# Transposed scores between the two scores of a unit, in four slots of the period

## The diff under test

`score` gets the tile's number `s` as an argument and issues one tile at a time. In the slots whose place in the period is 44, 46, 49 or 52, the second score is issued after `trans`, so that the order on TensorE is score, transposed, transposed, score. In all other slots it is as before. The slots are 124, 126, 129, 132 and so on each 80 slots, up to 692, eight times four. In the first seven periods the scores in them are those of `a1` groups, and the transposed scores are those of units 5 and 7 of the last `a0` group (slots 44 and 46: 256 and 128 columns wide) and of units 2 and 5 of `ca` (slots 49 and 52: 512 columns). In the last period they meet other groups. Nothing changes on the other engines.

```diff
+LATE = (44, 46, 49, 52)
...
-                def score(g, j):
+                def score(g, j, s):
                     c, pair = j // 2, j % 2
                     kw, _ = width(g, c)
-                    if j == 0:
+                    if j == 0 and s == 0:
...
-                    for s in range(2):
-                        h, tile = 2 * pair + s, 2 * (8 * g.n + j) + s
-                        if tile >= 2:
-                            pe.wait_ge(sem("max"), tile - 1)
...
+                    h, tile = 2 * pair + s, 2 * (8 * g.n + j) + s
+                    if tile >= 2:
+                        pe.wait_ge(sem("max"), tile - 1)
...
+                    late = G in UNIT and G % S in LATE
                     if G in UNIT:
-                        score(*UNIT[G])
+                        score(*UNIT[G], 0)
+                        if not late:
+                            score(*UNIT[G], 1)
                     turn_over(G)
                     keep_warm(G)
                     if G in TRANS:
                         trans(*TRANS[G])
+                    if late:
+                        score(*UNIT[G], 1)
                     few_rows(G)
```

More of the change, by code:

```diff
@@ L518, in score @@
                             pe.wait_ge(sem("qkc"), 96 * (g.mix + 1))
-                    for s in range(2):
-                        h, tile = 2 * pair + s, 2 * (8 * g.n + j) + s
-                        if tile >= 2:
-                            pe.wait_ge(sem("max"), tile - 1)
[L523 to L527, removed]
+                    h, tile = 2 * pair + s, 2 * (8 * g.n + j) + s
+                    if tile >= 2:
+                        pe.wait_ge(sem("max"), tile - 1)
+                    if main(g):
+                        lhsT, rhs = qs[32 * h:32 * h + 32, g.gr, ch(c)], kp[32 * h:32 * h + 32, g.gr, 0:kw]
+                    else:
+                        lhsT, rhs = qc[0:96, h, ch(c)], kc[0:96, h, 0:kw]
+                    mm(SCO + s, slice(0, kw), lhsT, rhs, True, True).then_inc(sem("score"), 1)
                 def max_rows(g):
```

## What the kernel has to compute

```python
def _L0_attn_ref(x, ...):                     # 16 heads of 8, causal
    ...
    scores = jnp.einsum('bhqd,bhkd->bhqk', q, k) / jnp.sqrt(jnp.float32(HEAD_DIM))
    scores = jnp.where(causal[None, None], scores, -jnp.inf)
    attn = jax.nn.softmax(scores, axis=-1)
    out = jnp.einsum('bhqk,bhkd->bhqd', attn, v)
    ...
def _L1_attn_ref(hidden_states, ...):         # 16 heads of 8, then two attentions with 4 heads of 32
    ...
x = x + _L0_attn_ref(xn, ...) + _L0_ffn_ref(xn, ...)
xn = _layernorm(x, axis=-1)
x = x + _L1_attn_ref(xn, ...) + _L1_ffn_ref(xn, ...)
```

## The kernel as it stood

| what | value |
|---|---|
| median of 3 runs | 1731.88 us (1725.42 to 1732.21) |
| the profiled execution | 1729.47 us, span 1727.3 us |
| TensorE busy | 1521.0 us (88% of the span) |
| VectorE busy | 1181.1 us (68%) |
| ScalarE busy | 1051.0 us (61%) |
| GpSimd busy | 790.9 us (46%) |
| mean granted TensorE clock | 0.958 |
| share of TensorE in the chain that ended last | 62% (VectorE 14%, ScalarE 9%) |

### Profiler output for the unedited kernel

How to read it: one execution, slowest core, us unless ns; L and a number is a source line. 1 busy time by engine, 2 the same in 40 slices (tenths; PEclk the granted TensorE clock), 3 DMA queues, 4 the chain that set the end, 5 groups by cost and what they waited for, 6 DMA issues and landing times.

```text
span 1727.3 us, 33661 instructions
## 1 busy us (share of the span) xinstructions
PE 1521.0 (88%) x11497; PEld 652.7 (38%) x11497; DVE 1181.1 (68%) x3135; ACT 1051.0 (61%) x2322; POOL 790.9 (46%) x725
## 2 busy tenths in 40 slices
PE   3587898999899999999899999999899999889878
PEld 1353452245333543345333533345333533232232
DVE  7454578557985789667886788567976677477422
ACT  2372475667657765677567765677667765636542
POOL 5246345534645455354654565354644461501120
PEclk9998799999999999999999999999999999989877
DMA  7652551236212631146213621244213620201010
GB/s 283 205 153 74 157 142 30 67 99 177 64 40 80 166 96 50 63 114 162 64 41 93 183 73 47 71 140 129 65 51 95 181 69 7 62 13 38 0 37 7
DMA packets 138872, 159.32 MB, mean 92 GB/s; under 512 B 15744, under 2 KB 100304, under 8 KB 137808
## 3 DMA queue, kind: packets, MB, share of 16 engines
q1 hardware_dynamic: 134608, 148.79, 29.8%
q0 software_dynamic: 4096, 8.40, 1.7%
HBM read 115.96 MB, written 40.85 MB: 91 GB/s over the span
## 4 chain that ended last, share of the span: by engine, by line
PE 62%; DVE 14%; ACT 9%; issue 6%; DMA 4%; SPq 3%; POOL 2%; ACTq 0%; DVEq 0%; POOLq 0%
PE banks L466 59%; DVE negmax L891 7%; ACT probs L1235 3%; ACT hm L1304 3%; DMA qkc<-relm 2%; POOL xslots L1430 1%; DVE h L1116 1%; ACT L1235 1%; PE banks L743 1%; SPq L1592 1%; PE banks L696 1%; DVE h L1111 1%; DVE r_b L1141 1%; ACT h L1353 1%; POOL yg L1445 0%
## 5 line engine op out<-in xcount | busy, mean ns | idle before, releaser
L1235 ACT ACTIVATE probs<-banks 128x512 f32<-128x512 f32 (+3 forms) x1216 | 581.8, 535 | 380.1 <-PE banks L466 375.6
L891 DVE TENSOR_REDUCE negmax<-banks 128x1 f16<-128x512 f32 x768 | 492.2, 685 | 142.0 <-PE banks L466 139.0
L887 DVE CUSTOM_DVE_ANT_0 scr<-banks,mask_row 128x384 bf16<-128x384 f32 (+3 forms) x512 | 230.1, 487 | 148.7 <-PE banks L466 146.6
L466 PE MATMUL banks<-kp,qs 32*128 32x512 f16 (+3 forms) x1024 | 242.0, 357 | 55.1 <-DVE negmax L891 23.4
L466 PE MATMUL banks<-probs,vp 128*32 128x512 f32 (+3 forms) x2048 | 240.8, 544 | 0.5 <-POOL probs L1408 0.5
L466 PE MATMUL banks<-qs,kp 32*128 32x512 f16 (+3 forms) x1024 | 212.2, 351 | 16.6 <-ACT probs L1235 12.0
L1496 POOL TENSOR_TENSOR h_lo<-h,h_hi 128x512 f16<-128x512 f32 x96 | 112.8, 1191 | 223.5 <-ACT h_hi L1347 134.0
L1436 POOL TENSOR_TENSOR hl<-hm,hh 128x512 f16<-128x512 f32 x120 | 139.8, 1166 | 155.4 <-DVE hh L1058 155.4
L1304 ACT ACTIVATE hm<-banks,wt 128x128 f32<-128x128 f32 x480 | 137.8, 375 | 68.3 <-PE banks L466 67.9
L466 PE MATMUL banks<-qkc 97*128 97x512 f16 (+1 forms) x512 | 167.8, 400 | 9.9 <-DVE negmax L891 3.0
L466 PEld LDWEIGHTS banks<-kp,qs 32*128 32x128 f16 x1024 | 65.2, 92 | 259.7 <-DVE negmax L891 100.6
(11 more groups left out here) (217 smaller groups left out, 2439.0 us busy)
## 6 DMA issues: line engine op xcount, KB each, us to landing
wt<-wexp SPq DMA_DIRECT2D x120, 258.0 KB, 3.1
wt<-wexp SPq DMA_DIRECT2D x120, 256.0 KB, 3.4
qkc<-relm SPq DMA_DIRECT2D x96, 128.0 KB, 3.4
qs<-relq SPq DMA_DIRECT2D x64, 128.0 KB, 2.6
kp<-relk SPq DMA_DIRECT2D x64, 128.0 KB, 2.9
relm<-halves SPq DMA_DIRECT2D x32, 256.0 KB, 2.2
xg<-xslots SPq DMA_DIRECT2D x24, 256.0 KB, 3.0
yslots<-yv SPq DMA_DIRECT2D x24, 256.0 KB, 3.7
```

Source lines behind the costliest of these rows:

```text
L466: return nc.tensor.matmul(psum[rows_, bank, cols_], lhsT, rhs, start=start, stop=stop)
L887: v.tensor_tensor_reduce(scr[:, s, 0:kw], psum[:, SCO + s, 0:kw], mask_row[:, T - kw:T], -1.0, 3e38, ALU.add, ALU.min, negmax[:, g.n % 2, ...
L891: v.tensor_reduce(negmax[:, g.n % 2, NC * h + c:NC * h + c + 1], psum[:, SCO + s, 0:kw], AX.X, ALU.max, negate=True).then_inc(sem("max"), 1)
L1235: a.activation(keys(g, c)[:, 2 * pair + s, q0:T], psum[:, TRA + s, q0:T], ACT.Exp, scale=SCALE[main(g)]).then_inc(sem("exp"), 1)
```

## Timing with the edit

About level: a run takes 0.34% less time than it did.

| | before | after |
|---|---|---|
| median of 20 runs each | 1728.92 us | 1721.95 us |
| span of the profiled execution | 1727.3 us | 1719.9 us |
| TensorE busy | 1521.0 us | 1519.0 us |
| VectorE busy | 1181.1 us | 1177.2 us |
| TensorE in the chain that ended last | 62% (VectorE 14%) | 65% (VectorE 12%) |

The ratio is 0.9966 with a 95% interval of 0.995 to 0.9981: the change makes the kernel faster by 5.9 us of 1729 (3.3 to 8.6 us). The two medians differ by 7.0 us, which lies in that interval. The change is inside the 0.5% that was called "within", and it is clear of noise.

The account below looks back on a forecast made before the run. TensorE was taken as the bound, often stopping for VectorE. Savings of 1.0 us a period, less slot 52's lost share, left 0.65 us; over seven and a half periods about 5 us, from 1731.88 to 1727 us, range 1717 to 1737 us.

Parts of the forecast that it names:

- within: Whole kernel: outcome class of a time within 0.5% of the kernel before, given a chance of 0.61.
- Step 1: Slots 44 and 46: the transposed pair moved into TensorE's gap between the two scores saves 0.2 us and 0.1 us.
- Step 2: Slot 49: filling TensorE's gap saves 0.35 us, which passes on because VectorE waits 0.55 us for the next score.
- the rival of the prediction: Transposed pair waits for ScalarE, holding second score and VectorE 0.3 us in 30 slots: about 1741 us; over 0.5% slower: 0.14.
- Step 3: Slot 52: the 0.35 us saved is lost, since the next scores wait 0.37 us for VectorE, which runs without pause.

## Afterwards

### Why the prediction was right in its amount and wrong in its way

The prediction was 1727 us, about 5 us saved, in a range from 1717 to 1737 us; measured were 1722 us, by the ratio of the runs 5.9 us saved (3.3 to 8.6). The amount and the direction hold. The path does not.

**The main cause.** The gain shown comes from a small VectorE operation that stands until a GpSimd operation beside it ends. In slot 46 the transposed scores now start 0.59 us earlier against the rest. ScalarE takes the exponentials 0.39 us earlier, and with it GpSimd its causal mask, its gathers and then a subtraction of 1.16 us. VectorE's operation on 32 numbers a row, which stands until that subtraction ends, takes 0.45 us instead of 0.83 us; the row maxima and the scores of the next slot follow 0.33 us earlier. Four slots later VectorE is ahead of GpSimd's next long sum instead of behind it: the first of four small operations no longer stands, the next two are not held up by the sum, only the fourth stands, and by slot 54 the kernel is 0.67 us ahead. With that subtraction put one slot earlier and TensorE's order left as it was, the kernel gained the same 0.67 us a period and timed 0.9969; with both, 0.67 us again and not twice that. The Trainium skill, "SBUF — State Buffer", section "SBUF: two separate sides", says that VectorE and GpSimd share a pair of SBUF ports as an exclusive lock: whichever starts first, a GpSimd operation or a VectorE operation in a two-port mode or with two SBUF inputs (this one only against a GpSimd operation that reads SBUF), has it for its whole instruction. The trace agrees: the ends lie 0.04 to 0.05 us apart in slot 48, and an operation of slot 52 with two SBUF inputs that takes 0.18 us free took 1.11 us when it came 0.21 us behind GpSimd's, while a row sum with one input took 0.19 us beside it.

**Step 1, the gap in slots 44 and 46: wrong.** The prediction gave 0.2 and 0.1 us to TensorE for the transposed pair moved into the 0.60 us between the two scores. It measured 0.00 us. The row that it rested on already said so: the pair and the second score both started at 822.97. Products on 32 rows of the array run side by side, so the pair behind the score had taken no time of its own. The Trainium skill, "TensorE: Matmul & The Clock Gate", section "Part 3: Packing small matmuls — row/col tiling", says that products in different groups of 32 rows run concurrently, and the trace agrees. With slot 44 alone changed no later slot moved.

**Step 2, 0.35 us from slot 49 that passes on: wrong.** With slots 49 and 52 alone changed, slot 50 came 0.09 us earlier, and by slot 54 nothing of it was left. The term of 0.35 us was too large: the first score took 0.32 us and not 0.25 us until the next product could start, and the product behind the unit came 0.32 us behind the second score, where it had come 0.21 us behind the transposed one. So it started only 0.19 us earlier, and its second half then followed 0.53 us behind the first instead of 0.44 us. In the full change the exchange in slot 49 cost 0.10 us: slot 50 came 16.77 us after slot 43 there, and 16.67 us with slots 46 and 52 alone changed. There the second transposed score also waited for ScalarE, 0.26 us at its weight load, and the second score behind it. That is the rival of the prediction on a small scale; the 0.3 us in each of 30 slots that it would need did not come. Why the next product took longer is not shown.

**Step 3, slot 52's share, put at 0.35 us, is lost because VectorE runs without a pause: right that it is lost.** With slots 49 and 52 alone, slot 53 was 0.12 us earlier and slot 54 exactly as before; with slots 44 and 46 alone, slot 54 came as early as in the full change. TensorE did save there (0.28 us between slots 52 and 53 in the full change): a 97-row transposed score starts 0.31 us behind a 32-row score, not together with it.

**The sum.** 0.65 us a period was predicted, 0.67 us measured, from terms none of which is the real one, and over seven and a half periods where the traces show it in five. The agreement is a coincidence. What the prediction left out is what an earlier end of the transposed scores starts on three other engines, and a 0.83 us duration of an operation on 32 numbers beside others of 0.17 to 0.20 us.

**What stays open.** The traces show the 0.67 us in the five middle periods, 3.4 us. The first period and the last two lack it; in the first the subtraction of GpSimd does not run yet (its first slot is 206). The remaining 2.5 us of the measured 5.9 us are within the interval, but no trace assigns them. Low-clock stretches of TensorE come at different places in each execution: in the kernel before, slots 43 to 56 took 30.95 us undisturbed and 32.0 us with one of 3.4 us in them. The kernel with only slots 49 and 52 changed timed 0.9981, lower than the 0.00 us that its slot 54 shows, so about 0.2% is the level below which these timings tell nothing here. Whether the change also makes such stretches rarer was not settled.

### What to carry to other kernels

Before you give a saving to an engine, look whether the moved instructions have starts of their own; two rows with the same start in the timeline run side by side and free no time. Then follow what the earlier result starts on the other engines, and look for small VectorE operations that take several times their usual duration: if they end with a GpSimd operation, try to shift that one by a slot: here it gave the whole gain directly. A matching total proves no path; undoing the change slot by slot does, and slot starts in a trace resolve 0.05 us where timings of the whole kernel resolve about 3 us.

### What the hardware showed that I had not expected

- VectorE operations on 128x32 numbers in SBUF (`TENSOR_SCALAR`, and `TENSOR_TENSOR` with two inputs) took 0.18 us free, 0.83 us and 1.11 us beside a GpSimd operation of 1.16 to 1.27 us; those held up ended within 0.05 us of it. A row sum and a reciprocal in SBUF took 0.19 and 0.18 us beside one, and row maxima from PSUM their usual 0.69 us.
- Beside the preparation of an indirect DMA on GpSimd (0.94 us) the operation on the gates took 0.30 us and ended with it within 0.01 us; it had begun 0.65 us into the preparation.
- Between a 32-row score and a 97-row transposed score, in either order, there were 0.31 to 0.32 us from start to start when nothing was waited for; between 32-row products 0.00 us.
- The low clock in the last period had one of two lengths, 3.4 or 13.7 us in the same 20 us, in executions of one and the same kernel, worth 3.5 us.
